# Encoder attention output turned by VectorE block transposes, with the first normalisation on ScalarE and another order of work

### What does this kernel compute?

```python
q, k, v = (proj(W[l], b[l]) for W, b in ((Wq, bq), (Wk, bk), (Wv, bv)))   # 16 heads of 8
Qp, Kp = _favor_phi(q, omega[l]), _favor_phi(k, omega[l])                # exp features, 16 a head
# causal linear attention in chunks of 128 rows
scores = where(tril, einsum('bhcim,bhcjm->bhcij', Qc, Kc), 0)
num = einsum('bhcij,bhcjd->bhcid', scores, Vc) + einsum('bhcim,bhcmd->bhcid', Qc, kv_pre)
den = scores.sum(-1) + einsum('bhcim,bhcm->bhci', Qc, ks_pre)
a = num / (den[..., None] + 1e-6)
a = einsum('bsd,de->bse', a, Wo[l]) + bo[l]
h1 = _layer_norm(out + a, g1[l], be1[l])
y = relu(einsum('bsd,df->bsf', h1, W1[l]) + bf1[l])                      # 512 wide
y = einsum('bsf,fd->bsd', y, W2[l]) + bf2[l]
out = _layer_norm(h1 + y, g2[l], be2[l])
```

### What was edited?

The numerators and denominators now go to one of two PSUM tiles in turn. VectorE reads them there with a transpose of 32 x 32 blocks, adds the small constant, takes the reciprocal, multiplies, and block-transposes the result into the operand of the output projection. The rows of the output weight are put in another order on the host to match. Gone are both kinds of TensorE transposition of the attention output and the two ScalarE copies. ScalarE applies the first normalisation, as scale and bias, from a shift that VectorE computes. The first scores of the next group are issued ahead of the turn of the hidden rows, which comes ahead of the turn of the keys; the first up projection now stands at the start of the pass, ahead of the states.

```diff
@@ -294,10 +293,9 @@
         kt = s.sb("kt", [P, 2, 2, P])
         st = s.sb("st", [P, 2, 2, P])
         sm = s.sb("sm", [P, 2, 4, 4, P])
-        osb = s.sb("osb", [P, 2, 2 * P])
+        oT = s.sb("oT", [P, 8, 32])
         den = s.sb("den", [P, 2, NH])
-        at = s.sb("at", [P, TILES, D])
-        aT = s.sb("aT", [P, G])
+        aT = s.sb("aT", [P, 2, G])
         xb = s.sb("xb", [P, TILES, D])
         h = s.sb("h", [P, TILES, D])
...
@@ -438,6 +440,7 @@
             def scores(it, t):
                 b = it % 2
                 if t == 0:
+                    pe.wait_ge(f_ready, 4 * it + 4)
                     pe.wait_ge(qx0_ready, 2 * it + 2)
                     pe.wait_ge(qx1_ready, 2 * it + 2)
                 if 4 * it + t:
@@ -451,13 +454,13 @@
 
             def combine(it, t):
                 b = it % 2
-                if 4 * it + t:
-                    pe.wait_ge(o_ready, 4 * it + t)
+                if 4 * it + t >= 2:
+                    pe.wait_ge(oT_ready, 4 * it + t - 1)
                 if t == 1:
                     pe.wait_ge(st_ready, it + 1)
                 pe.wait_ge(sm_ready, 4 * it + t + 1)
                 for f in range(2):
-                    where = [b_o[32 * r:32 * r + 32, f * P:(f + 1) * P] for r in range(4)]
+                    where = [b_o[t % 2][32 * r:32 * r + 32, f * P:(f + 1) * P] for r in range(4)]
                     for par in range(2):
                         for r in range(4):
                             ins = pe.matmul(where[r], vx[:, b, t, 8 * f + 2 * r + par, :], sm[:, t % 2, r, 2 * f + par, :],
@@ -470,20 +473,6 @@
                                             skip_group_check=True)
                 ins.then_inc(av_done, 1)
 
-            def turn(it, t):
-                pe.wait_ge(o_ready, 4 * it + t + 1)
-                if 4 * it + t:
-                    pe.wait_ge(a_ready, 4 * it + t)
-                if t % 2 == 0 and 2 * it + t // 2:
-                    pe.wait_ge(aT_ready, 2 * it + t // 2)
-                for f in range(2):
-                    ins = pe.transpose(b_t[:, f * P:(f + 1) * P], osb[:, t % 2, f * P:(f + 1) * P], ident[:, :])
-                ins.then_inc(ot_done, 1)
-
-            def turn_back(it, t):
-                pe.wait_ge(a_ready, 4 * it + t + 1)
-                pe.transpose(b_t[:, (2 + t % 2) * P:(3 + t % 2) * P], at[:, t, :], ident[:, :]).then_inc(at_done, 1)
-
             def turn_input(it):
                 if it >= 3:
...
@@ -554,11 +543,11 @@
                 ins.then_inc(st_done, 1)
 
             def out_projection(it):
-                pe.wait_ge(aT_ready, 2 * it + 2)
+                pe.wait_ge(a_ready, 4 * it + 4)
                 if valid(it + 2):
                     pe.wait_ge(q_ready, it + 3)
                 for t in range(TILES):
-                    ins = pe.matmul(b_b[:, t * D:(t + 1) * D], aT[:, t * P:(t + 1) * P],
+                    ins = pe.matmul(b_b[:, t * D:(t + 1) * D], aT[:, it % 2, t * P:(t + 1) * P],
                                     mats[:, layer(it), C_WO:C_WO + D], start=True, stop=True)
                 ins.then_inc(wo_done, 1)
...
@@ -595,23 +584,13 @@
             def iteration(i):
                 att, nxt, prev, ffn = valid(i), valid(i + 1), valid(i - 1), valid(i - 2)
 
-                if att:
-                    scores(i, 0)
-                if prev:
-                    turn_back(i - 1, 2)
+                if ffn:
+                    up(i - 2, 0)
                 if att:
                     states(i)
-                if ffn:
-                    up(i - 2, 0)
-                if prev:
-                    turn(i - 1, 3)
-                if att:
                     combine(i, 0)
                 if ffn:
                     up(i - 2, 1)
-                if prev:
-                    turn_back(i - 1, 3)
-                if ffn:
                     down(i - 2, 0)
                     up(i - 2, 2)
 
@@ -620,9 +599,6 @@
                 if ffn:
                     down(i - 2, 1)
                     up(i - 2, 3)
-                if att:
-                    turn(i, 0)
-                if ffn:
                     down(i - 2, 2)
                 if nxt:
                     turn_input(i + 1)
@@ -630,14 +606,11 @@
                     combine(i, 1)
                 if ffn:
                     down(i - 2, 3)
-                if att:
-                    turn_back(i, 0)
                 if nxt:
                     queries(i + 1)
 
                 if att:
                     scores(i, 2)
-                    turn(i, 1)
                 if nxt:
                     keys(i + 1)
                 if prev:
@@ -646,21 +619,21 @@
                     values(i + 1)
 
                 if att:
-                    turn_back(i, 1)
                     scores(i, 3)
                 if nxt:
                     query_exponents(i + 1)
                 if att:
                     combine(i, 2)
-                    turn(i, 2)
                 if nxt:
                     key_exponents(i + 1)
                 if att:
                     combine(i, 3)
                 if nxt:
-                    turn_keys(i + 1)
+                    scores(i + 1, 0)
                 if prev:
                     turn_hidden(i - 1)
+                if nxt:
+                    turn_keys(i + 1)
 
             pe.wait_ge(masks_ready, 8)
             for i in range(-1, last + 2):
...
         def _(act):
-
-            def output(it, t):
-                act.wait_ge(av_done, 4 * it + t + 1)
-                act.activation(osb[:, t % 2, :], b_o[:, 0:2 * P], ACT.Identity, bias=epsb[:, :]).then_inc(o_ready, 1)
 
             def hidden(it, f):
                 act.wait_ge(hid_done, 4 * it + f + 1)
                 act.activation(hid[:, f, :], b_b[:, :], ACT.Relu,
                                bias=cols[:, layer(it), K_BF1 + f:K_BF1 + f + 1]).then_inc(hid_ready, 1)
 
-            def attended(it, half):
-                act.wait_ge(at_done, 4 * it + 2 * half + 2)
-                act.activation(aT[:, 2 * half * P:2 * (half + 1) * P], b_t[:, 2 * P:4 * P], ACT.Copy
-                               ).then_inc(aT_ready, 1)
+            def normed(it):
+                act.wait_ge(shift_ready, it + 1)
+                if it:
+                    act.wait_ge(h1_step, it)
+                for t in range(TILES):
+                    ins = act.activation(y1[:, t, :], h[:, t, :], ACT.Identity, scale=rstd[:, 0, t:t + 1],
+                                         bias=shift[:, t:t + 1])
+                ins.then_inc(y1_ready, 1)
 
             def turned(it):
                 act.wait_ge(xt_done, it + 1)
...
@@ -721,40 +694,28 @@
                 att, nxt, prev, ffn = valid(i), valid(i + 1), valid(i - 1), valid(i - 2)
                 if ffn:
                     hidden(i - 2, 0)
-                if att:
-                    output(i, 0)
                 if ffn:
                     hidden(i - 2, 1)
-                if prev:
-                    attended(i - 1, 1)
-                if ffn:
                     hidden(i - 2, 2)
                     hidden(i - 2, 3)
                 if nxt:
                     turned(i + 1)
-                if att:
-                    output(i, 1)
                 if nxt:
                     key(i + 1)
                     query_squares(i + 1)
-                if att:
-                    attended(i, 0)
-                if nxt:
                     features(i + 1, qf, 0)
-                if att:
-                    output(i, 2)
                 if nxt:
                     parities(i + 1)
                     features(i + 1, kf, 1)
-                if att:
-                    output(i, 3)
+                if prev:
+                    normed(i - 1)
+                if prev:
+                    turned_hidden(i - 1)
                 if nxt:
                     turned_keys(i + 1)
...
@@ -778,14 +739,24 @@
 
             def normalise(it, t):
                 n = 4 * it + t + 1
-                dve.wait_ge(ot_done, n)
-                o = b_t[:, 0:2 * P].rearrange("p (a k j d) -> p a k j d", k=2, j=2, d=DH)
-                dve.reciprocal(den[:, t % 2, :].rearrange("p (a j) -> p a j", j=2), o[:, :, 1, :, 0]
-                               ).then_inc(den_ready, 1)
+                dve.wait_ge(av_done, n)
+                if n > 1:
+                    dve.wait_ge(a_ready, n - 1)
+                dve.transpose(oT[:, :, :].rearrange("p (b f) c -> p b f c", f=2),
+                              b_o[t % 2][:, 0:2 * P].rearrange("p (f b n) -> p b f n", f=2, n=32)).then_inc(oT_ready, 1)
+                dve.wait_ge(oT_ready, n)
+                dve.tensor_scalar(den[:, t % 2, :].rearrange("p (b j) -> p b j", j=2), oT[:, :, 16:32:DH], 1e-6, None, ALU.add
+                                  ).then_inc(eps_ready, 1)
+                dve.wait_ge(eps_ready, n)
+                dve.reciprocal(den[:, t % 2, :], den[:, t % 2, :]).then_inc(den_ready, 1)
                 dve.wait_ge(den_ready, n)
```

(61 more changed lines are left out.)

### Where does the old version spend its time?

The page is one execution under the profiler, slowest core; times in us unless marked ns, Lnnn a source line. Parts: engine busy times, 40 slices in busy tenths (PEclk is TensorE's granted clock), DMA queues, the critical chain, the costliest instruction groups (busy, mean ns, idle before and its releaser), DMA issues. The chain is left out here.

```text
span 2634.4 us, 66940 instructions
## 1 busy us (share of the span) xinstructions
PE 2286.0 (87%) x28592; PEld 1519.6 (58%) x28592; DVE 1678.0 (64%) x4066; ACT 1050.1 (40%) x1940; POOL 980.0 (37%) x881
## 2 busy tenths in 40 slices
PE   1899999999999999999999779999757776688598
PEld 0566666666666666666666546666435555433365
DVE  2567766677666766677666545555477773278576
ACT  3333343334333343333433233333233432365465
POOL 2244545445454454545454511010122220376211
PEclk9999999999999999999999989999868876799799
DMA  4000000000000000100000000000000000200000
GB/s 149 1 2 2 2 2 2 2 1 2 2 1 2 2 2 2 50 1 1 2 2 2 1 1 1 1 1 1 0 2 4 4 4 4 90 0 1 5 13 17
DMA packets 13782, 25.15 MB, mean 10 GB/s; under 512 B 2224, under 2 KB 10800, under 8 KB 12720
## 3 DMA queue, kind: packets, MB, share of 16 engines
q1 hardware_dynamic: 13488, 20.87, 2.2%
HBM read 18.77 MB, written 2.10 MB: 8 GB/s over the span
## 5 line engine op out<-in xcount | busy, mean ns | idle before, releaser
L768 DVE TENSOR_TENSOR enc_sm<-enc_b_sc,enc_cm 128x2048 f32<-128x2048 f32 x192 | 440.0, 2292 | 272.7 <-PE enc_b_sc L448 272.3
L678 ACT ACTIVATE enc_hid<-enc_b_b,wts_cols 128x512 f32<-128x512 f32 x192 | 131.9, 687 | 293.0 <-PE enc_b_b L578 293.0
L463 PE MATMUL enc_b_o<-enc_sm,enc_vx 128*32 128x128 f32 x6144 | 225.2, 275 | 19.5 <-DVE enc_sm L768 19.5
L463 PEld LDWEIGHTS enc_b_o<-enc_sm,enc_vx 128*32 128x32 f32 x6144 | 159.5, 109 | 109.3 <-issue 107.7
L448 PE MATMUL enc_b_sc<-enc_qx,enc_kf 32*128 32x256 f32 x3072 | 220.0, 400 | 0.0
L589 PE MATMUL enc_b_a<-wts_mats,enc_hid 128*128 128x128 f32 x1536 | 213.1, 282 | 0.0
L589 PEld LDWEIGHTS enc_b_a<-wts_mats,enc_hid 128*128 128x128 f32 x1536 | 187.5, 192 | 41.2 <-issue 25.7
L578 PE MATMUL enc_b_b<-enc_h1T,wts_mats 128*128 128x512 f32 x384 | 205.9, 618 | 3.0 <-ACT enc_h1T L717 1.6
L448 PEld LDWEIGHTS enc_b_sc<-enc_qx,enc_kf 32*128 32x128 f32 x3072 | 138.7, 184 | 91.0 <-issue 86.5
L1208 DVE TENSOR_TENSOR moe_hid<-moe_b_v,moe_act 128x512 f32<-128x512 f32 x128 | 88.4, 690 | 147.3 <-ACT moe_act L1128 147.3
L373 POOL TENSOR_TENSOR enc_ksq<-enc_k 128x512 f32<-128x512 f32 x48 | 49.9, 1040 | 314.5 <-ACT enc_k L692 314.5
(11 more groups left out here) (350 smaller groups left out, 5117.6 us busy)
## 6 DMA issues: line engine op xcount, KB each, us to landing
wts_mats<-in_enc_mats SPq DMA_DIRECT2D x6, 768.0 KB, 11.1
fir_tz<-in_dlt_long SPq DMA_DIRECT2D x4, 1024.0 KB, 8.0
wts_rows<-in_enc_rows SPq DMA_DIRECT2D x6, 448.0 KB, 11.3
top_resid<-in_x SPq DMA_DIRECT2D x8, 256.0 KB, 4.8
wts_mats<-in_moe_up SPq DMA_DIRECT2D x1, 2048.0 KB, 7.9
out_y<-moe_row SPq DMA_DIRECT2D x8, 256.0 KB, 2.3
wts_mats<-in_moe_down SPq DMA_DIRECT2D x1, 1024.0 KB, 9.9
late_up<-in_moe_up SPq DMA_DIRECT2D x1, 576.0 KB, 10.9
```

The lines of the kernel that those rows point to most:

```text
L463: ins = pe.matmul(where[r], vx[:, b, t, 8 * f + 2 * r + par, :], sm[:, t % 2, r, 2 * f + par, :], start=(f == 0 and par == 0), stop=(par = ...
L678: act.activation(hid[:, f, :], b_b[:, :], ACT.Relu, bias=cols[:, layer(it), K_BF1 + f:K_BF1 + f + 1]).then_inc(hid_ready, 1)
L768: dve.tensor_tensor(sm[:, t % 2, :, :, :], b_sc[:, :, :].rearrange("p r (j i) -> p r j i", j=4), cm[:, :].unsqueeze(1).unsqueeze(1).to_bro ...
```

### How fast was the old version?

| | before |
|---|---|
| median of 3 runs | 2638.28 us (2635.69 to 2640.45) |
| the profiled execution | 2636.27 us |
| its span | 2634.4 us |
| TensorE busy (matmul) | 2286.0 us, 87% |
| VectorE busy | 1678.0 us, 64% |
| ScalarE busy | 1050.1 us, 40% |
| GpSimd busy | 980.0 us, 37% |
| mean granted TensorE clock | 0.942 |

### What was predicted before the run?

The prediction took TensorE, paced where the next queries' exponents need VectorE's value sums, as the bound: each of 48 encoder groups gains 2.2 us and pays 2.3, some 5 us in all, giving 2643 us, range 2592 to 2682.

### Did it help?

About level: a run takes 0.43% more time than it did.

| | before | after |
|---|---|---|
| median of 7 runs | 2637.5 us | 2649.61 us |
| ratio after / before | | 1.0043, 95% interval 1.0029 to 1.0056 |
| span of the profiled execution | 2634.4 us | 2648.0 us |
| TensorE busy (matmul) | 2286.0 us | 2242.1 us |
| VectorE busy | 1678.0 us | 1829.4 us |

The kernel became slower by 0.43%, 12 us. TensorE does 44 us less, and none of it is gained.

A forecast was written before the change was run, and what follows sets the result against it.

The forecast's parts named there:

- The division grows from 0.57 to 1.6 us: Each of four VectorE normalisations per encoder group grows to 1.6 us; one, between mask and value sums, adds 1.0 us.
- TensorE gains 2.2 us: Per encoder group, from removed transpositions, the wait for the turned output, VectorE's 3.4 us normalisation and smaller waits; 106 us in all.
- waits of ScalarE's normalisation and of the uncovered copy: Hidden turn waiting for ScalarE's normalisation, and its 0.77 us copy before the first up projection: about 1.3 us per group.
- the twelve transpositions: TensorE transpositions removed per encoder group, about 0.11 us each from start to start, 1.3 us together.
- the pass comes to 29.84 us: An encoder group of 29.74 us gains 2.2 us and pays 2.3, so it becomes about 29.84 us.
- 0.1 us times 48 is 5 us: The net loss of 0.1 us per group over the encoder's 48 groups, some 5 us for the kernel.
- VectorE's 3.4 us normalisation: VectorE work removed from each encoder group, listed among the sources of TensorE's 2.2 us gain without its own price.

### Why was the prediction right: the transpositions were saved, and given back where VectorE paces the encoder?

**The main cause.** The encoder's 48 passes are paced by one stretch on VectorE: the masking of tile 2's scores (mask 2), the division of tile 1 (all of VectorE's work on that tile's numerators and denominators), the attention sum, and the value sums of the next group, for which TensorE's next exponents wait. The change put a longer division of tile 1 into it: from the mask's start to the exponents it took 4.47 us before and 5.49 after, and TensorE, idle there for 0.19 us before, waits 1.49 us in a pass, 68.5 us in 46 of them. With this one division moved behind mask 3 (that of tile 3), and nothing else, the changed kernel fell from 2649.6 to 2604.0 us, 36 us below the kernel before (2640.0 in the same runs). A further 0.44 us transpose in the stretch brought the changed kernel to 2690.4 us, 41 more, some 20 of them by a lower clock of TensorE; one behind mask 3 cost nothing, 2648.7 us, though there the next operation on VectorE became as much shorter.

**Forecast and measurement.** I forecast 2643 us, in effect no change, in a range of 2592 to 2682, with slower (0.42) the likeliest by a little over faster (0.40). It was 2649.6; that it came out slower was near a toss-up. The parts of the sum, for each pass:

- *The division grows from 0.57 to 1.6 us and lengthens the pacing stretch by 1.0.* Held: it grew by 1.02 us. The pieces were 0.44 (estimated 0.45), 0.18 (0.17), 0.25, 0.29 (0.28) and 0.31 (0.31) us, in 918.49 to 920.09, 1.6 us. Of the pass's other three divisions one took 1.6 us as well and two, outside the stretch, 2.5 and 2.8, for the reason given below. The durations of transposes elsewhere in the same kernel were the right source. The Trainium skill, page "VectorE: DVE Perf Modes", section "The three transpose paths", gives 311 ns for 128x128 in bf16 on VectorE; this trace has 0.311 us for it in float32.
- *TensorE gains 2.2 us, and waits of ScalarE's normalisation and of the uncovered copy take back 1.3.* The net of 0.9 held: everything outside the stretch shrank by 0.90 us, from 25.27 to 24.37. But both terms were too large, and that they cancel is luck. TensorE's work in a pass fell by 1.09 us (28.68 to 27.59) where the twelve transpositions were to give 1.3, and 0.28 of it fell inside the stretch, where VectorE paces and nothing is gained. Outside it 0.81 us of work and 0.87 of waits went, a gain of 1.7. New waits took back 0.78: 0.43 for the copy, 0.18 for the normalisation, 0.16 for the query features.
- *So the pass comes to 29.84 us.* It was 29.86, by two errors that cancel.
- *0.1 us times 48 is 5 us.* Here the size was off: the kernel lost 12 us, and the profiled spans differ by 13.6. From the first mask to the last the encoder lost 6.8 us (1406.95 to 1413.73). It began 0.9 us earlier, and its drain, from the last mask to the next stage's first transposition, took 55.4 instead of 51.8 us. TensorE was busy 27.23 us in the drain at a granted clock of 0.68, and 24.06 at 0.76 before; how much of the 3.6 us is the clock, and how much longer chains with no other groups in flight, isn't shown. That makes some 9.5 us. Another 4.1 came between the first and the third stage behind the encoder, where the instructions are the same; I can't say why, and a part of it may be chance of a single profile.

**What the forecast had not seen.** It named VectorE's 3.4 us normalisation among what is removed, but gave it no price, and priced only what ScalarE's would cost. Together with its order of work, this part of the change is a gain: with the block transposes alone, the normalisation on VectorE and the old order, the kernel took 2697.3 us. VectorE then had 3.4 us of normalisation and a division stretched to 3.3 us ahead of mask 0, and TensorE waited a second time in each pass, 78.1 us in all. The transposes alone lose 57 us, and the ScalarE part with its order brings back 48; the two halves of that part weren't run apart.

### What carries over to other kernels?

When work moves from a busy engine to an idle one, look for the place it takes in the receiving engine's order, not for that engine's share: VectorE was busy 64% of the span before and 69% after, yet a division of 1.6 us between mask 2 and the value sums, moved behind mask 3, made a pass 0.91 us shorter (29.86 to 28.95). Where the moved work has a late user, as this division has (its result is used in the next pass), put it behind the operations that the bottleneck waits for: here that alone turned 12 us lost into 36 won. A short stall of TensorE can cost more than its length where the clock falls behind it, as in the run with the further transpose (16 us by durations, 41 measured), so a sum of durations can fall short there.

### What was unexpected of the hardware?

**VectorE's small operations in SBUF stretch while GpSimd works.** The same 128x128 product took 0.29 us in two of the four divisions of a pass of the changed kernel, and over 1 us in the two others, beside GpSimd operations:

```profile
911.34 1.28 POOL L391 TENSOR_TENSOR enc_h<-enc_h,wts_rows 128x512 f32<-128x512 f32 x1
911.61 1.16 DVE L754 TENSOR_TENSOR enc_oT<-enc_oT,enc_den 128x128 f32<-128x128 f32 x1
...
919.46 0.29 DVE L754 TENSOR_TENSOR enc_oT<-enc_oT,enc_den 128x128 f32<-128x128 f32 x1
...
926.95 1.30 POOL L415 TENSOR_TENSOR enc_xb<-top_x,wts_rows 128x512 f32<-128x512 f32 x1
...
927.34 1.05 DVE L754 TENSOR_TENSOR enc_oT<-enc_oT,enc_den 128x128 f32<-128x128 f32 x1
```

Each long one ends within 0.2 us of the end of the GpSimd operation beside it (912.77 and 912.62, 928.39 and 928.25). In the kernel before, the product read its numerators from PSUM and took 0.291 to 0.293 us in all its 192 executions; from SBUF it takes 0.666 on the mean. The Trainium skill, page "SBUF — State Buffer", section "Who interferes with whom", says that a VectorE instruction with two SBUF inputs contends with a GpSimd instruction that reads SBUF; for this product the trace agrees. The addition of the small constant (128x16), which has one such input, took 0.62 us instead of 0.18 in one of these divisions too. The product in the pacing stretch met no GpSimd work (the nearest, 918.07 to 919.11, ended before it), so the 1.02 us by which the stretch grew don't hang on this; with the block transposes alone the division of tile 2 does, at 3.3 us.

**TensorE's clock behind a wait.** With waits of 1.5 us a pass the changed kernel had a granted clock of 1.00 in its exponents; with 1.8 us, the further transpose in the stretch, the clock was at its lower level, 1.2 GHz, behind about a third of the waits, and the exponents took 3.31 us instead of 1.91. So 0.33 us more of stall cost 0.85 us a pass on the mean (41 us over 48). With the block transposes alone TensorE waited 1.49 and 1.69 us in the pass shown, and the granted clock was 1.00 behind both.
